# Four sets of column weights and two of products in the space of three and three

**Trace summary.** The page is one execution under the profiler, slowest core; times in us unless marked ns, Lnnn a source line. Parts: engine busy times, 40 slices in busy tenths (PEclk is TensorE's granted clock), DMA queues, the critical chain, the costliest instruction groups (busy, mean ns, idle before and its releaser), DMA issues.

```text
span 1333.6 us, 10825 instructions
## 1 busy us (share of the span) xinstructions
PE 1155.3 (87%) x3144; PEld 483.0 (36%) x3144; DVE 1138.1 (85%) x1364; ACT 1089.7 (82%) x1686; POOL 86.3 (6%) x81
## 2 busy tenths in 40 slices
PE   5989999999971888897898888878889888999996
PEld 4333333333330333333343333433333333444443
DVE  2277888787968999999999999999999999996573
ACT  4488898888757999898899888979988988996660
POOL 0000110010100001000200010002000100000010
PEclk9989999999995999999999999999999999999998
DMA  8989888887873444433343344245235433333210
GB/s 318 307 300 296 288 297 314 280 267 275 322 254 127 163 142 163 187 134 129 135 154 142 127 173 168 108 165 174 110 131 197 153 120 140 134 127 135 82 44 16
DMA packets 76562, 243.42 MB, mean 183 GB/s; under 512 B 12576, under 2 KB 22176, under 8 KB 70864
## 3 DMA queue, kind: packets, MB, share of 16 engines
q1 hardware_dynamic: 76496, 242.67, 51.8%
HBM read 238.25 MB, written 4.39 MB: 182 GB/s over the span
## 4 chain that ended last, share of the span: by engine, by line
PE 34%; ACT 31%; DVE 17%; issue 14%; DMA 3%; SPq 1%; DVEq 0%; POOL 0%; POOLq 0%; ACTq 0%
ACT weights L575 18%; PE ps_all L660 13%; PE ps_all L743 12%; ACT logits L555 11%; DVE products L1022 6%; DVE logits L918 5%; PE ps_all L675 2%; PE ps_all L690 2%; DVE holes L903 2%; DMA chunks<-in_adj_t 1%; PE ps_all L692 1%; ACT shift L553 1%; DVE heads L1045 1%; DMA neg_e_bc<-neg_e 1%; PE ps_all L767 1%
## 5 line engine op out<-in xcount | busy, mean ns | idle before, releaser
L743 PE MATMUL ps_all<-products,x_sb 128*128 128x512 f32 x1536 | 708.2, 612 | 139.3 <-DVE products L1022 138.7
L575 ACT ACTIVATE weights<-neg_max_bc,e_col 128x512 f32<-128x512 f32 x768 | 487.6, 707 | 29.1 <-DVE products L1022 29.1
L1022 DVE TENSOR_TENSOR products<-weights,chunks 128x1536 f32<-128x1536 f32 x256 | 447.5, 1765 | 51.5 <-PE ps_all L743 34.9
L743 PEld LDWEIGHTS ps_all<-products,x_sb 128*128 128x128 f32 x1536 | 287.7, 193 | 550.0 <-issue 357.8
L555 ACT ACTIVATE logits<-logits,shift 128x2048 f32<-128x2048 f32 (+3 forms) x204 | 359.9, 1764 | 6.6
L918 DVE CUSTOM_DVE_ANT_0 logits<-holes,neg_e_bc,neg_max 128x2048 f32<-128x2048 bf16 (+3 forms) x156 | 311.9, 2007 | 1.8
L660 PE MATMUL ps_all<-chunks,x_sb 128*128 128x512 f32 x512 | 253.3, 621 | 0.0
L513 ACT ACTIVATE masks<-chunks 128x1024 bf16<-128x1024 f32 x128 | 130.5, 1044 | 42.1 <-DMA chunks<-in_adj_t 28.7
L918 DVE CUSTOM_DVE_ANT_0 logits<-holes,neg_e_bc 128x2048 f32<-128x2048 bf16 (+3 forms) x96 | 145.8, 1531 | 8.5 <-DMA neg_e_bc<-neg_e 7.5
L660 PEld LDWEIGHTS ps_all<-chunks,x_sb 128*128 128x128 f32 x512 | 90.0, 192 | 102.0 <-issue 101.6
L489 POOL TENSOR_TENSOR chunks<-chunks,keep_sb 128x128 f32<-128x128 f32 x68 | 65.1, 977 | 750.5 <-DMA chunks<-in_adj_t 750.5
(11 more groups left out here) (95 smaller groups left out, 439.4 us busy)
## 6 DMA issues: line engine op xcount, KB each, us to landing
chunks<-in_adj_t SPq DMA_DIRECT2D x272, 512.0 KB, 4.1
row_sb<-in_adj SPq DMA_DIRECT2D x44, 1024.0 KB, 5.5
row_sb<-in_adj SPq DMA_DIRECT2D x14, 768.0 KB, 5.2
neg_e_bc<-neg_e SPq DMA_DIRECT2D x8, 768.0 KB, 8.5
row_sb<-in_adj SPq DMA_DIRECT2D x12, 512.0 KB, 5.6
neg_max_bc<-stats SPq DMA_DIRECT2D x8, 768.0 KB, 4.3
scale_bc<-stats SPq DMA_DIRECT2D x8, 768.0 KB, 4.7
row_sb<-in_adj SPq DMA_DIRECT2D x14, 256.0 KB, 3.8
```

What stands on the lines that cost most here:

```text
L575: return nc.scalar.activation(weight, neg_max_bc[:, g % 2, k, :], ACT.Sigmoid, bias=e_col[:, column:column + 1])
L743: last = nc.tensor.matmul(ps_u[g % 2][k], x_sb[:, s, :], products[:, c % SETS, k, :], start=(s == 0), stop=(s == TILES - 1))
L1022: nc.vector.tensor_tensor(own, weights[:, c % SETS, :, :], slot.unsqueeze(1).broadcast_to([P, HEADS, W]), ALU.mult)\
```

**Old kernel.**

| what | value |
|---|---|
| time, median of 3 | 1335.75 us (1335.45 to 1336.44) |
| profiled execution, its own time | 1335.43 us |
| its span in the profile | 1333.6 us |
| busy: PE / DVE / ACT | 1155.3 / 1138.1 / 1089.7 us |
| column products, L1022: x256, mean, idle before | 1765 ns, 51.5 us (34.9 of it released by L743) |
| column matmuls, L743: idle before, released by L1022 | 138.7 us |
| column weights, L575: x768, mean, idle before | 707 ns, 29.1 us |
| row units, L918, DVE, 128x2048: mean | 2007 ns |

**Task.**

```python
hW = h @ W
hp = (adj > 0) @ hW;  hm = (adj < 0) @ hW
e_plus  = leaky_relu(concat([hp, hm]) @ a)
e_minus = leaky_relu(concat([hm, hp]) @ a)
att = where(adj > 0, e_plus[None, :], NEG_INF)
att = where(adj < 0, e_minus[None, :], att)
att = softmax(att, axis=1)
head = (att * adj) @ hW
...
out = layernorm(x + de * gru_edge(adj @ h, h) + dn * gru_node(mean(heads), h))
```

**Patch.** The weights get four sets and the products two; the waits for a free set follow: ScalarE may begin the weights of step c once product c-4 is made (before: c-3), and VectorE may begin product c once the matmuls of step c-2 are done (before: c-3). The memory of both rings together stays the same. The path for negative entries, which these inputs do not take, has its ring size changed alike.

```diff
-RING, MASKS, SETS = 6, 4, 3
+RING, MASKS, WEIGHTS, PRODUCTS = 6, 4, 4, 2
...
-            weights = sb2("weights", [P, SETS, HEADS, W])
-            products = sb2("products", [P, SETS, HEADS, W])
+            weights = sb2("weights", [P, WEIGHTS, HEADS, W])
+            products = sb2("products", [P, PRODUCTS, HEADS, W])
...
-                        if c >= SETS:
-                            act.wait_ge(product_ready, c - SETS + 1)
+                        if c >= WEIGHTS:
+                            act.wait_ge(product_ready, c - WEIGHTS + 1)
                         for k in range(HEADS):
-                            ins = weigh(g, weights[:, c % SETS, k, :], k, s * CROWS + k)
+                            ins = weigh(g, weights[:, c % WEIGHTS, k, :], k, s * CROWS + k)
...
-                        last = nc.tensor.matmul(ps_u[g % 2][k], x_sb[:, s, :], products[:, c % SETS, k, :],
+                        last = nc.tensor.matmul(ps_u[g % 2][k], x_sb[:, s, :], products[:, c % PRODUCTS, k, :],
...
-                    own = products[:, c % SETS, :, :]
-                    if c >= SETS:
-                        dve.wait_ge(unit_done, c - SETS + 1)
+                    own = products[:, c % PRODUCTS, :, :]
+                    if c >= PRODUCTS:
+                        dve.wait_ge(unit_done, c - PRODUCTS + 1)
```

More of the change, by code:

```diff
@@ L247, in gnn_kernel @@
         unit_weights = weights[:, :, :, :].rearrange("p s k i -> p (s k) i")
-        UNITS = SETS * HEADS
+        UNITS = WEIGHTS * HEADS
         u_input, eye_loaded, setup_loaded = sem("u_input"), sem("eye_loaded"), sem("setup_loaded")
@@ L1016, in step_products @@
                     slot = chunks[:, (COLUMN_CHUNKS + c // 2) % RING, s % 2, :]
-                    own = products[:, c % SETS, :, :]
-                    if c >= SETS:
-                        dve.wait_ge(unit_done, c - SETS + 1)
+                    own = products[:, c % PRODUCTS, :, :]
+                    if c >= PRODUCTS:
+                        dve.wait_ge(unit_done, c - PRODUCTS + 1)
                     if not negative:
                         dve.wait_ge(weight_ready, c + 1)
-                        nc.vector.tensor_tensor(own, weights[:, c % SETS, :, :], slot.unsqueeze(1).broadcast_to([P, HEADS, W]), ALU.mult)\
+                        nc.vector.tensor_tensor(own, weights[:, c % WEIGHTS, :, :], slot.unsqueeze(1).broadcast_to([P, HEADS, W]), ALU.mult)\
                           .then_inc(product_ready, 1)
```

**Effect.** Slower: a run takes 1.6% more time than it did.

The changed kernel takes 1355.51 us (median of 4, 1352.33 to 1356.85) against 1335.6 us beside it: ratio 1.0156, 95% interval 1.0143 to 1.017, so 19.9 us slower. The profiled execution took 1356.85 us, its span is 1355.1 us.

A forecast was written before the change was run, and what follows sets the result against it. VectorE was taken to set the pace from about 600 to 1200 us, then TensorE. 1335.75 + 21 + 10 + 5 - 4 was given as about 1367 us, lowered for overlap to 1363 us, range 1342 to 1382.

The forecast's parts named there:

- What bounds the kernel: Whole kernel: VectorE sets the pace from about 600 to 1200 us, TensorE from 1200 us, with the row units over.
- The fourth weight set gives back 4 us: VectorE's waits for ScalarE's weights, 6.7 us: the fourth set can give back that at most, say 4 us.
- Mixing blocks, 3.5 us for each of six tails, 21 us: Under VectorE's pace, mixing and gates keep TensorE from the steps; two product sets then cost 3.5 us a tail, 21 us.
- Gate and turning blocks, 10 us: The shorter gate and turn blocks of TensorE add about 1 us each, 10 us together.
- The common pattern of one or two products between row units should cost nothing: VectorE's products between row units: no cost, since a step is done before the product after next begins.
- TensorE's own last stretch, 5 us: TensorE's stage: five VectorE tail pieces exceed the 0.8 us of slack for a step, about 1 us each, 5 us.
- The strongest way to the other side: Blocks mostly meet VectorE in row work, the fourth weight set removes waits: about 1331 us; chance of faster 0.06.
- taken off for overlap: Whole sum: stops partly overlap with other waits, so 1363 us was said in place of about 1367 us.

**Why the prediction was right in direction and range, and where it was off.**

The forecast was 1363 us, from a sum given as 1367 us (its terms add up to 1367.75 us); the measured time is 1355.5 us, 19.9 us slower than before. The main cause of that is the loss of the third product set: with products cut to two and the weights left at three, the kernel takes 1356.6 us, all of the loss. VectorE sets the pace up to about 1180 us. With two sets it can begin a product only when TensorE has done the step of the product two before, and the third set had taken up such lags: from 450 to 1200 us VectorE waits for TensorE 26.0 us in place of 6.0. The lags come from two sources. One is TensorE's work on the tails (mixing, gates, turning) between its steps: with those matmuls cut to 8 columns the loss was 11.7 in place of 19.9 us, 8 us less. The other is stretches in which TensorE has half its clock: with its idle gaps filled besides, the loss was 5.5 us, 6 us less, of which 4.4 us are a gain of the kernel with two product sets and 1.8 us a loss of the one with three.

- **What bounds the kernel (VectorE up to 1200 us, then TensorE): right.** VectorE's idle time released by TensorE went from 34.9 to 60.3 us. The 25.8 us of such waits that the forecast quotes as the start are of 600 to 1260 us; before 1200 us, where they cost time, there were only 6.0 us from 450 us on. TensorE's lag at the end, 21.4 us, had built up to 19.6 us before it took over the pace.
- **The fourth weight set gives back 4 us: too much.** The 6.7 us of waits for weights are those of 600 to 1260 us, not a bound for the kernel, which has 15.6 us of them. But with four weight sets and three of products the kernel takes 1335.12 us beside 1334.94 us, nothing off, and the waits for weights are still 15.6 us: they are not for want of a free weight set. With two product sets the fourth weight set takes off 1.1 us (1356.6 to 1355.5), which the intervals don't hold apart.
- **Mixing blocks, 3.5 us for each of six tails, 21 us: the step that was most mis-sized.** They cost 9.2 us in the trace. For the tail that was counted through, at 784 us before, the forecast said 4 us later and the trace shows 4.1 us (a stop of 6.02 us, less the two of 1.43 and 0.52 us that stood there before). The others show 0, 2.5, 0, 1.3 and 1.3 us. The mistake was to multiply one tail by six. That one has two products in a row just as the block begins, and in both traces a step at half clock ahead of it (4.14 and 4.54 us in place of 2.84 us for its six matmuls). That these two things make it the dearest is read from the trace, and was not tested.
- **Gate and turning blocks, 10 us: 3.5 us.** Only three gate blocks and one turning block have an extra stop of 0.3 us or more behind them.
- **"The common pattern of one or two products between row units should cost nothing": this step failed.** It was argued from a step of 2.6 us, which holds at full clock. The profiled execution has 15 stretches of 3.4 us at half clock between 450 and 1200 us (9 before); each puts TensorE back by about 1.7 us. VectorE's extra stops behind steps at half clock, with no tail work ahead, come to 6.5 us (0.5 us of them at 435 us, behind an earlier stretch). With the tails' matmuls made narrow the loss was 11.7 us; with TensorE's idle gaps filled with useless matmuls besides, it was 5.5 us.
- **TensorE's own last stretch, 5 us: 1.8 us.** TensorE waits there once, 0.99 us, for the product behind VectorE's work on the norm; the other 0.8 us was not traced:

```profile
1231.15 18.65 PE L743 MATMUL ps_all<-products,x_sb 128*128 128x512 f32 x42 [0.99 <-DVE products L1022]
```

- **The strongest way to the other side**, in which the blocks mostly meet VectorE in row work and the fourth weight set removes waits (1331 us), was half true of the blocks. But the fourth weight set brought nothing.

So the direction was forecast for the right reason, the lost product set, but the number came near partly by luck, with errors of opposite sign: blocks 18 us too dear (31 against 12.7 us) and the last stretch 3 us, against the clock's 6.5 us left out and 4 us of gain that did not come; 4 us had been taken off for overlap, for which the forecast had no row.

On the clock, the Trainium skill (TensorE: Matmul & The Clock Gate, HAM oscillation — how this bites in real kernels) describes matmul bursts parted by waits after which the next burst starts at half clock, again and again. The trace agrees in kind: TensorE waits for VectorE 2.43 us ahead of the stretch at 626.7 us and 2.76 us ahead of the one at 790.5 us. It differs in what is lost: here the halved clock cost nothing that was measured while there were three product sets. With narrow tails and three sets, filling the gaps took the stretches from 15 to 1, and the time went from 1323.07 to 1324.87 us. With two sets the same filling took it from 1334.76 to 1330.32 us.

What stays open: how the last 5.5 us of the loss, with narrow tails and filled gaps, divide among the remaining half-clock stretches, the last stretch and the stops at full clock (one of 1.04 us). The shares of 8 and 6 us come from kernels with narrow tails, in which TensorE idles more, and need not add up in the same way with full ones. Filling gaps in the kernel with full tails was not tried. The profiled executions alone show the share of the clock weakly: with narrow tails the loss was 10.7 us with 15 half-clock stretches and 9.0 us with 6, in the slowest of the seven executions with filled gaps. That a row unit moved away from the blocks would save the same was not tried.

**What to carry to other kernels.**

Size a ring between two engines of nearly equal load by the longest lag of the consumer, not by its mean step. Here 2.6 us a step against a product every 3.6 us looked like room enough, and one set fewer cost 1.6%. Count lags from both sources, other work of the consumer between the steps and its own slow stretches, at several places of the trace and not at the one that shows best. And before adding a set, ask whether its absence is what the wait is for: VectorE waited 15.6 us for weights with three weight sets and with four.

**What the runs showed of the hardware that was not expected.**

- TensorE's waits between steps are followed by 3.4 us at half clock at some places and not at others. After the change the stretches at 626.7 and 790.5 us begin within 0.5 us of the end of a wait of 2.43 and 2.76 us. With narrow tails a wait of 2.77 us ended at 783.60 us, and the next step took 2.84 us, at full clock. So the length of the last wait alone does not tell.
- The kernel with two product sets has more such stretches than the one before (15 against 9 between 450 and 1200 us). It may be a loop, in which a stopped producer makes gaps for the consumer and these lower its clock. That was not tested, and with narrow tails both kernels have 15.
- Useless matmuls in idle gaps kept the clock up and paid where the ring was short (1334.76 to 1330.32 us), and did not where it was long enough (1323.07 to 1324.87 us).
- Useless matmuls of 384 columns placed after steps without regard to the gaps paid nothing (1336.39 us), though the profiled execution had 7 half-clock stretches in place of 15. The ten executions of that kernel differ by 8 us, and the slower ones have the lower mean clock.
